# A Mamba-2 scan of 128-token blocks, rewritten in 64-token chunks with small tiles on TensorE

## The chip, the cores and the metric

The kernel runs on one Trainium2 chip, on all eight cores. Each core handles one of eight images by itself and no core talks to another. The metric is the device time of the slowest core in microseconds (us), as the median over runs.

## The reference

For one image x of 64 x 64 positions and 384 channels (4096 tokens), with 12 heads of 64 channels and a state of 16:

```python
zxbcdt = xf @ W_in                       # z 768, x 768, B 16, C 16, dt 12
dt = softplus(zxbcdt[..., -12:] + dt_bias)
xBC = silu(depthwise_conv3x3(xBC) + b_conv)
y, _ = ssd_minimal_discrete(x_inner * dt[..., None], A * dt, B, C, 64)
y = y + x_inner * D_param                # per head
y = layernorm(y) * gamma + beta
y = (y * silu(z)) @ W_out
```

`ssd_minimal_discrete` is the chunked form of a linear recurrence. Inside a chunk, token l takes from token s the product C_l . B_s times exp(sum of A*dt between them) times x_s*dt_s, for s up to l. Between chunks a state of 16 x 64 per head is carried, decayed by the chunk's total. The result does not depend on the length of the chunk. Around this stand a group norm and a residual ahead, and a second layer of box sums behind, both untouched by the change.

## The kernel before

**Tiling.** A core walks over 8 tiles of 512 tokens (`TILES`, `t`), each of 4 slots of 128 tokens (`SUBS`, `i`; `s = 4 * t + i`). The five engines run programs of their own (`@block.tensor` is PE, `vector` DVE, `scalar` ACT, `gpsimd` POOL, `sync` the DMA queue). `walk_scan` calls each engine's `slot` once per slot, and the order in which a `slot` is written is the order in which its engine executes. Engines wait for each other through counting semaphores. Nothing but these written orders decides what stands ahead of what.

**A slot before the change.** PE turns the convolved x of 128 tokens (L707, six transposes) and B and C (L708, L712) into the PSUM tensor `turned`. It sums the decays of four heads at a time into the two banks of `ring` (L734, three groups), from `a_tri`, which POOL masks ahead of it (L437). ACT turns the sums into exponentials in `mix`, and DVE multiplies them by the masked C.B product `bc_m` (L1333). PE transposes the scaled C (L742, copied by ACT as `cs`), and the previous slot's normed y (L585). Then it adds up y in the banks of `y_sums`: D*x as a product with a diagonal matrix (`direct`, L680), the state's part (`of_state`, L685), and the part inside the block, head by head (`mixed`, L692). The last product is the block's contribution to the state (L772), which DVE masks (`gained`, L1346) and adds (L1350), and which ACT spreads over a block-diagonal `state_diag` (`spread_state`).

**Work that shares the slot.** Between these stand the projections: x of the next tile (`in_proj`, L522), z (`z_proj`, L563), and the output (`out_proj`, L576), in `middle()` and `late(part)`. Slots 0 and 2 of a tile carry z, slots 1 and 3 carry the output; slot 2 has the short `bc_proj` (L539) in place of two `in_proj`. DVE runs the 3x3 convolution of the next tile as single taps (L1145), laid over the slot by the table `CONV_PARTS[i][0..3]` in four parts: ahead of `bc_m`, ahead of `mix`, behind `mix`, and behind that. `bc_conv` is the convolution of B and C, nine dependent small operations (L1188, L1191).

**What the chain names.** All work of ACT goes through one helper, so it stands under L853. ACT loads one function table for Exp and another for Silu in each slot.

A matmul of float32 operands is issued as two instructions in the trace, so counts there are twice those of the code; transposes and products of float32r operands count once.

## Time and profile before

| what | value |
|---|---|
| median of 3 runs | 902.89 us (902.62 to 903.26) |
| profiled execution | 903.7 us, span of the slowest core 901.8 us |
| PE busy | 820.6 us, 91% |
| DVE busy | 716.5 us, 79% |
| ACT busy | 554.8 us, 62% |
| POOL busy | 255.5 us, 28% |

The span is read in three stretches: about 98 us of group norm, first projections and setup, then the 32 slots, then the second layer. One tile of four slots takes 82.8 us in the middle of the run. Busy shares are averages; which engine sets the pace in a slot is read from the chain and the windows.

### The profile page before, as it was taken

The numbers are of one execution on the slowest core, as the hardware profiler recorded it, in microseconds if no ns is written. First come the engines' busy times: TensorE is split into PE (matmuls) and PEld (weight loads), VectorE is DVE, ScalarE is ACT, GpSimd is POOL, SyncE is SP. The second block draws the span as 40 slices with busy tenths as digits, with TensorE's granted clock in tenths as the row PEclk, the third lists the DMA queues.
The fourth block names the chain that finished last, engine by engine and source line by source line (L and its number), as shares of the span: only waits on it lengthen the run. The fifth ranks groups of instructions, "written<-read, shape, count | busy, mean of one in ns | idle before, by whom it ended". The sixth has DMA issues, their size and how long they took to land.

```text
span 901.8 us, 15169 instructions; the slowest of 8 cores (896.1 to 901.8 us)
## 1 busy us (share of the span) xinstructions
PE 820.6 (91%) x5726; PEld 701.2 (78%) x5726; DVE 716.5 (79%) x1165; ACT 554.8 (62%) x1086; POOL 255.5 (28%) x342
## 2 busy tenths in 40 slices
PE   0499699999999999999999999999998997699996
PEld 0254478888888888888888888888877887599995
DVE  4789489898989898988989898989786532389896
ACT  0352668657766767576577667675665552288885
POOL 2106522222322222222223222222223200055655
PEclk9999699999999999999999999999999998699999
DMA  8600000000000000000000000000000000011111
GB/s 261 218 1 1 0 1 1 1 18 2 19 18 1 19 1 19 1 19 1 19 1 19 18 1 20 1 18 1 19 1 18 19 2 22 17 45 62 54 55 69
DMA packets 17623, 24.42 MB, mean 27 GB/s; under 512 B 2800, under 2 KB 14096, under 8 KB 17168
## 3 DMA queue, kind: packets, MB, share of 16 engines
q1 hardware_dynamic: 17552, 23.46, 8.0%
q8 instruction: 46, 0.75, 0.3%
q14 instruction: 25, 0.20, 0.1%
HBM read 17.16 MB, written 6.29 MB: 26 GB/s over the span
## 4 chain that ended last, share of the span: by engine, by line
PE 74%; issue 9%; DVE 8%; POOL 4%; ACT 3%; DMA 2%; SPq 1%; DVEq 0%; POOLq 0%; ACTq 0%
PE proj L576 11%; PE proj L522 9%; PE proj L563 9%; PE y_sums L692 8%; PE turned L813 5%; PE ring L734 3%; PE y_sums L680 3%; PE y_sums L685 3%; DVE conv_out L1145 3%; PE ring L823 3%; PE y_sums L823 2%; POOL a_tri L437 2%; PE proj L509 2%; PE ring L772 2%; PE turned L707 2%
## 5 line engine op out<-in xcount | busy, mean ns | idle before, releaser
L1145 DVE SCALAR_TENSOR_TENSOR conv_out<-conv_in,w_conv,conv_out 128x512 f32<-128x512 f32 x336 | 248.5, 801 | 0.0
L437 POOL TENSOR_SCALAR_AFFINE_SELECT a_tri<-a_hi 128x512 fp32r<-128x512 f32 x96 | 65.3, 680 | 472.2 <-PE ring L734 472.2
L576 PE MATMUL proj<-gate,w_out 128*128 128x256 f32 x540 | 125.5, 382 | 0.0
L692 PEld LDWEIGHTS y_sums<-x_dt,mix 128*128 128x128 f32 x768 | 97.6, 191 | 17.0 <-DVE mix L1333 8.8
L576 PEld LDWEIGHTS proj<-gate,w_out 128*128 128x128 f32 x540 | 100.2, 190 | 12.9
L692 PE MATMUL y_sums<-x_dt,mix 128*128 128x64 f32 x768 | 96.7, 269 | 4.5 <-DVE mix L1333 4.5
L853 ACT ACT_TABLE_LOAD x66 | 84.7, 1283 | 2.5 <-PEq L1475 1.3
L1346 DVE TENSOR_TENSOR gained<-ring,pair_mask 96x256 f32<-96x256 f32 x32 | 13.4, 418 | 90.7 <-PE ring L772 90.7
L853 ACT ACTIVATE gate<-proj 128x512 f32<-128x512 f32 x48 | 28.4, 592 | 88.8 <-PE proj L563 88.8
L437 POOL TENSOR_SCALAR_AFFINE_SELECT a_tri<-a_lo 128x512 fp32r<-128x512 f32 x96 | 76.7, 799 | 0.0
L853 ACT ACTIVATE mix<-ring 128x512 f32<-128x512 f32 x96 | 53.7, 592 | 30.2 <-PE ring L734 30.2
L853 ACT ACTIVATE y_affine<-turned,chan 128x128 f32<-128x128 f32 x192 | 70.2, 462 | 3.1 <-PE turned L585 3.1
L1333 DVE TENSOR_TENSOR mix<-mix,bc_m 128x512 f32<-128x512 f32 x96 | 63.1, 707 | 3.5 <-ACT mix L853 3.2
L734 PE MATMUL ring<-a_tri,after_r 128*128 128x512 f32 x192 | 58.6, 414 | 7.4 <-ACT mix L853 5.5
L853 ACT ACTIVATE cs<-ring 96x256 f32<-96x256 f32 x32 | 12.2, 381 | 68.1 <-PE ring L742 68.1
L563 PE MATMUL proj<-xz_hi,w_z_hi 128*128 128x256 f32 x288 | 54.0, 296 | 0.0
L813 PE MATMUL turned<-xres,conv_out 128*128 128x128 f32 x384 | 49.7, 281 | 0.4 <-ACT conv_out L853 0.4
L563 PE MATMUL proj<-xz_hi,w_z_lo 128*128 128x256 f32 x288 | 49.7, 280 | 0.0
L563 PE MATMUL proj<-xz_lo,w_z_hi 128*128 128x256 f32 x288 | 49.6, 280 | 0.0
L853 ACT ACTIVATE conv_out<-proj 128x384 f32<-128x384 f32 x86 | 36.3, 493 | 20.1 <-PE proj L804 20.1
L680 PEld LDWEIGHTS y_sums<-d_diag,conv_out 128*128 128x128 f32 x384 | 46.9, 191 | 1.9
L734 PEld LDWEIGHTS ring<-a_tri,after_r 128*128 128x128 f32 x192 | 32.3, 191 | 20.3 <-ACT mix L853 11.7
(175 smaller groups left out, 1802.8 us busy)
## 6 DMA issues: line engine op xcount, KB each, us to landing
xb<-in_x SPq DMA_DIRECT2D x8, 768.0 KB, 13.4
xres<-in_x SPq DMA_DIRECT2D x16, 384.0 KB, 3.3
out<-gate SPq DMA_DIRECT2D x32, 192.0 KB, 1.9
gate<-in_w_xbc SPq DMA_DIRECT2D x1, 1152.0 KB, 9.4
conv_out<-in_w_z SPq DMA_DIRECT2D x1, 1152.0 KB, 8.9
w_out<-in_w_out SPq DMA_DIRECT2D x1, 1152.0 KB, 10.4
xres<-in_band_c SPq DMA_DIRECT2D x1, 220.5 KB, 2.7
mix<-in_to_group SPq DMA_DIRECT2D x2, 48.0 KB, 7.7
```

Of the source, the lines that this page charges most:

```text
L437: e.affine_select(a_tri[:, n % 2, part].rearrange("p (h l) -> p h l", h=HG), a.unsqueeze(2).to_broadcast([P, HG, P]), pattern=[[0, HG], [1 ...
L522: mm = e.matmul(proj_of(tile, c)[:], w[:, k, c * P:(c + 1) * P], x[:, k], start=(n == 0 and k == 0), stop=(n == len(parts) - 1 and k == KC ...
L563: mm = e.matmul(proj[1][:, c * HALF:(c + 1) * HALF], w[:, k, (2 * q + c) * P:(2 * q + c + 1) * P], x[:, k], start=(n == 0 and k == 0), sto ...
L576: mm = e.matmul(proj[1][:, n * HALF:(n + 1) * HALF], w_out[:, k, m * P:(m + 1) * P], gate[:, h, k], start=(k == 0), stop=(k == ZC - 1))
L680: return e.matmul(y_sums[:, c // KC, (c % KC) * P:(c % KC + 1) * P], conv_out[:, u, c, tok], d_diag[:, c], start=(c % KC == 0), stop=False ...
L692: return e.matmul(y_sums[:, h // (HEADS // 2), at:at + HD], mix[:, h // HG, (h % HG) * P:(h % HG + 1) * P], x_dt[:, i % 2, h * HD:(h + 1) ...
L734: mm = e.matmul(ring[j % 2], after_r[:], a_tri[:, (s * NG + j) % 2, part], start=(part == 0), stop=(part == 1))
L813: mm = e.matmul(turned[:, n, k * P:(k + 1) * P], src[:, i % 2, k * P:(k + 1) * P], band, start=True, stop=True)
L823: mm = e.matmul(l1_sums(i)[:, n, BAND_LO[k]:BAND_HI[k]], src[:, i % 2, k * P:(k + 1) * P], band_c[:, k, 0:BAND_HI[k] - BAND_LO[k]], start= ...
L853: return e.activation(out, in_, func, **kw)
L1145: e.scalar_tensor_tensor(out=acc, in0=conv_in[:, c, dy:ROWS + dy, dx:dx + W], scalar=w_conv[:, c, tap:tap + 1], in1=acc, op0=ALU.mult, op1 ...
L1333: e.tensor_tensor(v, v, bc_m[:].unsqueeze(1).to_broadcast([P, HG, P]), ALU.mult).then_inc(mix_ready, 1)
```

## The change

- **Chunks.** `CK = 64`. The decays inside 128 tokens are cut into two chunks of 64, one on partitions 0 to 63 and one on 64 to 127. All 12 heads then fit into 768 columns (`CH`), 384 in each bank of `ring`. `a_tri` and `mix` become one buffer of 768 columns per part and slot.
- **POOL.** `mask_decays` runs once per slot: two tensor_tensor products of 128x768 with the mask `upto_rel`, in place of six affine selections of 128x512.
- **PE.** `mixed` issues, per head, two products of 64x64 tiles on the diagonal of the array, in two different banks. `of_state` issues two products of 64 tokens each. The state's product splits over the two chunks. These small tiles stand in one run at the end of the slot, behind an unsplit `late()`. `direct` becomes six transposes of `x_d`. B's transpose and C's selection use the whole array.
- **ACT.** One exponential of 768 columns in place of three of 512. Six operations make `x_d` = D*x. `y_norm` moves ahead. `spread_state` covers two states and moves behind `y_scale`.
- **DVE.** One `mix` product, a `gained` of twice the width and two state updates in two places: `state[:, 1]` behind `gained`, `state[:, 0]` later, behind the spread. In `CONV_PARTS`, taps and `bc_conv` of part 0 go to part 1, behind x*dt.

```diff
 CONV_PARTS = [
     [[], [(0, 0, 4)], [(0, 4, 10)], [(0, 10, 14)]],
-    [[(0, 14, TPP), (1, 0, 3)], [(1, 3, 6)], [(1, 6, 10)], [(1, 10, 12)]],
+    [[], [(0, 14, TPP), (1, 0, 6)], [(1, 6, 10)], [(1, 10, 12)]],
     [[], [(1, 12, TPP), (2, 0, 2)], [(2, 2, 7)], [(2, 7, 10)]],
-    [[(BCP, 0, TAPS)], [(2, 10, 13)], [(2, 13, TPP)], []],
+    [[], [(BCP, 0, TAPS), (2, 10, 13)], [(2, 13, TPP)], []],
 ]
...
             def mask_decays(n):
-                e.wait_ge(decay_summed, START + n - 1)
+                e.wait_ge(decay_summed, START + n)
                 for part, src in enumerate((a_hi[:].bitcast(F32), a_lo[:])):
-                    a = src[:, n * HG:(n + 1) * HG]
-                    e.affine_select(a_tri[:, n % 2, part].rearrange("p (h l) -> p h l", h=HG),
-                                    a.unsqueeze(2).to_broadcast([P, HG, P]), pattern=[[0, HG], [1, P]], base=0,
-                                    channel_multiplier=-1, compare_op=ALU.is_ge, fill=0.0).then_inc(a_tri_ready, 1)
+                    a = src[:, n * HEADS:(n + 1) * HEADS]
+                    e.tensor_tensor(a_tri[:, part].rearrange("p (h l) -> p h l", h=HEADS),
+                                    a.unsqueeze(2).to_broadcast([P, HEADS, CK]),
+                                    upto_rel[:].unsqueeze(1).to_broadcast([P, HEADS, CK]), ALU.mult).then_inc(a_tri_ready, 1)
...
                 def direct(c):
-                    return e.matmul(y_sums[:, c // KC, (c % KC) * P:(c % KC + 1) * P], conv_out[:, u, c, tok], d_diag[:, c],
+                    return e.matmul(y_sums[:, c // KC, (c % KC) * P:(c % KC + 1) * P], x_d[:, c], ident[:], is_transpose=True,
                                     start=(c % KC == 0), stop=False, skip_group_check=True)
                 def of_state(j):
-                    return e.matmul(y_sums[:, j, 0:HB], cs[:, j], state_diag[:, j], start=False, stop=False, skip_group_check=True)
+                    for c in range(2):
+                        own = slice(c * CK, (c + 1) * CK)
+                        mm = e.matmul(y_sums[own, j, 0:HB], cs[:, j, own], state_diag[:, c, j], start=False, stop=True,
+                                      tile_position=(0, c * CK), skip_group_check=True)
                 def mixed(h):
+                    for c in range(2):
+                        k = (h + c) % 2 * (HEADS // 2) + h // 2
+                        own = slice(c * CK, (c + 1) * CK)
+                        at = (k % (HEADS // 2)) * HD
+                        e.matmul(y_sums[own, k // (HEADS // 2), at:at + HD], mix[own, s % 2, k * CK:(k + 1) * CK],
+                                 x_dt[own, i % 2, k * HD:(k + 1) * HD], start=False,
+                                 stop=False, tile_position=(c * CK, c * CK), skip_group_check=True)
...
+                e.wait_ge(decay_exps_ready, s + 1)
+                for j in range(SJ):
+                    for g in range(PAIR_GROUPS):
+                        pair = j * PAIR_GROUPS + g
+                        for c in range(2):
+                            own = slice(c * CK, (c + 1) * CK)
+                            mm = e.matmul(ring[c][g * Q:(g + 1) * Q, j * P:(j + 1) * P], bc_scaled[own, 0, pair * Q:(pair + 1) * Q],
+                                          x_dt[own, i % 2, pair * P:(pair + 1) * P], start=True, stop=True,
+                                          tile_position=(c * CK, g * Q), skip_group_check=True)
+                mm.then_inc(state_product, 1)
                 if not first:
+                    e.wait_ge(cs_stored, s + 1)
                     y_transpose(s - 1)
...
-                for h in range(0, HG):
-                    mixed(h)
-                late(0)
-                for h in range(HG, 2 * HG):
-                    mixed(h)
-                late(1)
-                for h in range(2 * HG, HEADS):
-                    mm = mixed(h)
+                mm.then_inc(x_d_turned, 1)
+                late()
+                e.wait_ge(mix_ready, s + 1)
+                for h in range(HEADS):
+                    mixed(h)
+                e.wait_ge(state_spread, s + 1)
                 for j in range(SJ):
-                    of_state(j)
+                    mm = of_state(j)
                 mm.then_inc(y_summed, 1)
```

PE in slot 0 of a tile, from the decay sums on (`ring<-a_tri`); `proj<-x_hi`, `x_lo` are `in_proj`, `proj<-xz_hi`, `xz_lo` are `z_proj`, `ring` or `turned<-ident,bc_scaled` is C's transpose. Before:

```order
L734 MATMUL ring<-a_tri,after_r 128x512 x4
L522 MATMUL proj<-x_hi,w_xbc_hi 128x512 x3
L522 MATMUL proj<-x_lo,w_xbc_hi 128x512 x3
L522 MATMUL proj<-x_hi,w_xbc_lo 128x512 x3
L734 MATMUL ring<-a_tri,after_r 128x512 x2
L563 MATMUL proj<-xz_hi,w_z_hi 128x256 x3
L563 MATMUL proj<-xz_lo,w_z_hi 128x256 x3
L563 MATMUL proj<-xz_hi,w_z_lo 128x256 x3
L563 MATMUL proj<-xz_hi,w_z_hi 128x256 x3
L563 MATMUL proj<-xz_lo,w_z_hi 128x256 x3
L563 MATMUL proj<-xz_hi,w_z_lo 128x256 x3
L742 MATMUL ring<-ident,bc_scaled 96x128 x2
```

After:

```order
L724 MATMUL ring<-a_tri,after_r 128x384 x4
L522 MATMUL proj<-x_hi,w_xbc_hi 128x512 x3
L522 MATMUL proj<-x_lo,w_xbc_hi 128x512 x3
L522 MATMUL proj<-x_hi,w_xbc_lo 128x512 x3
L559 MATMUL proj<-xz_hi,w_z_hi 128x256 x3
L559 MATMUL proj<-xz_lo,w_z_hi 128x256 x3
L559 MATMUL proj<-xz_hi,w_z_lo 128x256 x3
L559 MATMUL proj<-xz_hi,w_z_hi 128x256 x3
L559 MATMUL proj<-xz_lo,w_z_hi 128x256 x3
L559 MATMUL proj<-xz_hi,w_z_lo 128x256 x3
L735 MATMUL turned<-ident,bc_scaled 96x128 x2
L743 MATMUL ring<-x_dt,bc_scaled 32x128 x12
```

The decays stand in one group of four matmuls of 384 columns ahead of `in_proj`, where a third group stood behind it, and the state's product (L743) has come in behind C's transpose. In both kernels the next row is the six transposes of y, which after the change wait for `cs` as well.

PE at the end of the same slot, from D*x on. Before:

```order
L680 MATMUL y_sums<-d_diag,conv_out 128x128 x6
L685 MATMUL y_sums<-state_diag,cs 128x384 x2
L692 MATMUL y_sums<-x_dt,mix 128x64 x4
L563 MATMUL proj<-xz_hi,w_z_hi 128x256 x3
L563 MATMUL proj<-xz_lo,w_z_hi 128x256 x3
L563 MATMUL proj<-xz_hi,w_z_lo 128x256 x3
L692 MATMUL y_sums<-x_dt,mix 128x64 x4
L563 MATMUL proj<-xz_hi,w_z_hi 128x256 x3
L563 MATMUL proj<-xz_lo,w_z_hi 128x256 x3
L563 MATMUL proj<-xz_hi,w_z_lo 128x256 x3
L692 MATMUL y_sums<-x_dt,mix 128x64 x4
L772 MATMUL ring<-x_dt,bc_scaled 32x128 x6
```

After:

```order
L672 MATMUL y_sums<-ident,x_d 128x128 x6
L559 MATMUL proj<-xz_hi,w_z_hi 128x256 x3
L559 MATMUL proj<-xz_lo,w_z_hi 128x256 x3
L559 MATMUL proj<-xz_hi,w_z_lo 128x256 x3
L559 MATMUL proj<-xz_hi,w_z_hi 128x256 x3
L559 MATMUL proj<-xz_lo,w_z_hi 128x256 x3
L559 MATMUL proj<-xz_hi,w_z_lo 128x256 x3
L689 MATMUL y_sums<-x_dt,mix 64x64 x24
L679 MATMUL y_sums<-state_diag,cs 64x384 x4
L704 MATMUL turned<-ident,conv_out 128x128 x6
L705 MATMUL turned<-ident,bc 128x32
L710 MATMUL turned<-cz,bc 64x64 x2
```

The projection z is no longer cut in two, the 24 head products (L689) and the four of the state (L679) follow each other, and the state's product (L772) has gone from the slot's end. The next rows of both are the next slot's.

ACT in slot 0 of a tile, from the copy of C on; `y_affine` is `y_scale`, `gate` is the silu of z, `state_diag` is the spread. Before:

```order
L853 ACTIVATE conv_out<-conv_in,w_conv 128x512 x2
L853 ACTIVATE mix<-ring 128x512 x2
L853 ACTIVATE conv_in<-conv_in 128x132
L853 ACTIVATE conv_in<-proj 128x8x64
L853 ACTIVATE mix<-ring 128x512
L853 ACTIVATE y<-y_sums,ln_rs 128x768
L853 ACTIVATE cs<-ring 96x256
L853 ACTIVATE state_diag<-state 32x2x128 x3
L853 ACTIVATE conv_out<-conv_in,w_conv 128x512
L853 ACT_TABLE_LOAD
L853 ACTIVATE table_probe<-minus_half 128x1
L853 ACTIVATE gate<-proj 128x512
```

After:

```order
L844 ACTIVATE mix<-ring 128x768
L844 ACTIVATE y<-y_sums,ln_rs 128x768
L844 ACTIVATE conv_out<-conv_in,w_conv 128x512 x2
L844 ACTIVATE conv_in<-conv_in 128x132
L844 ACTIVATE conv_in<-proj 128x8x64
L844 ACTIVATE x_d<-conv_out,d_chan 128x128 x6
L844 ACTIVATE cs<-turned 96x256
L844 ACTIVATE conv_out<-conv_in,w_conv 128x512
L844 ACT_TABLE_LOAD
L844 ACTIVATE table_probe<-minus_half 128x1
L844 ACTIVATE gate<-proj 128x512
L844 ACTIVATE y_affine<-turned,chan 128x128 x6
```

The norm of y goes ahead, `x_d` is new and stands ahead of `cs`, and `state_diag` goes behind the table load, the gate and `y_affine`.

## Rows read from the trace of the kernel before

**Rows 1.** Windows of four slots: us, busy PE, PEld, DVE, ACT, POOL, clock, DMA, GB/s.

```profile
429.20:447.40 18.20, 18.20 (x134) 16.02 (x130) 17.22 (x31) 13.22 (x27) 4.72 (x8) 1.00 0.09 23
447.40:471.20 23.80, 23.80 (x151) 20.60 (x148) 19.42 (x34) 16.04 (x30) 5.94 (x8) 1.00 0.00 1
471.20:487.80 16.60, 15.92 (x140) 13.14 (x137) 16.30 (x29) 11.17 (x22) 4.75 (x8) 1.00 0.08 25
487.80:512.00 24.20, 24.20 (x160) 20.77 (x157) 19.89 (x40) 15.57 (x30) 4.62 (x8) 1.00 0.01 2
```

**Rows 2.** Chain that ended last, slot 0 of a tile: start, us.

```profile
346.17 0.35 PE ring L548 x8
346.51 0.81 PE turned L707 x6
347.32 0.33 PE turned L708 x2
347.65 0.30 PE turned L712 x2
347.96 1.13 PE ring L734 x4
349.09 2.10 PE proj L522 x9
351.19 0.46 PE ring L734 x2
351.64 2.14 PE proj L563 x18
...
354.00 0.66 PE turned L585 x6
...
356.76 1.34 PE y_sums L680 x12
358.10 1.29 PE y_sums L685 x4
359.39 0.84 PE y_sums L692 x8
...
364.15 0.57 PE ring L772 x12
```

**Rows 3.** PE groups, one row: busy, mean ns, idle before.

```profile
L539 PE MATMUL proj<-xb,w_bc 128*32 128x256 f32 x186 | 12.0, 383 | 0.0
```

**Rows 4.** DVE groups of two SBUF inputs, by form.

```profile
L1333 DVE TENSOR_TENSOR mix<-mix,bc_m 128x512 f32<-128x512 f32 x96 | 63.2, 708 | 3.5 <-ACT mix L853 3.2
L1168 DVE TENSOR_TENSOR gate<-gate,y_affine 128x768 f32<-128x768 f32 x32 | 30.3, 947 | 7.2 <-ACT y_affine L853 7.2
```

**Rows 5.** POOL group of the one tensor_tensor of 768 columns.

```profile
L429 POOL TENSOR_TENSOR d_diag<-ident,d_chan 128x768 f32<-128x768 f32 x1 | 1.6, 1557 | 6.2 <-DMA w_out<-in_w_out 6.2
```

**Rows 6.** POOL, line L448 by itself: duration ns min/median/max.

```profile
L448 POOL TENSOR_TENSOR conv_out<-conv_out,x_dt x8: 1260/1307/11205, 66.0 to 93.8; 128x512 f32<-128x512 f32 x8
```

**Rows 7.** ACT groups by form.

```profile
L853 ACT ACT_TABLE_LOAD x66 | 84.7, 1283 | 2.5 <-PEq L1475 1.3
L853 ACT ACTIVATE y_affine<-turned,chan 128x128 f32<-128x128 f32 x192 | 70.5, 466 | 3.0 <-PE turned L585 3.0
L853 ACT ACTIVATE state_diag<-state 32x256 f32<-32x256 f32 x96 | 39.5, 411 | 0.7
L853 ACT ACTIVATE conv_out<-conv_in,w_conv 128x512 f32<-128x512 f32 x46 | 32.4, 722 | 0.9
L853 ACT ACTIVATE y<-y_sums,ln_rs 128x768 f32<-128x768 f32 x32 | 31.9, 997 | 8.2 <-POOL ln_rs L424 8.2
L853 ACT ACTIVATE conv_in<-proj 128x512 f32<-128x512 f32 x48 | 28.8, 600 | 17.8 <-PE proj L522 10.9 <-PE proj L509 5.8
L853 ACT ACTIVATE x_hi<-xb 128x1536 fp32r<-128x1536 f32 x7 | 10.6, 1515 | 3.3 <-DVE xb L1218 3.3
L853 ACT ACTIVATE conv_out<-ident,w_conv 128x128 f32<-128x128 f32 x18 | 5.5, 388 | 0.7 <-PE turned L608 0.7
```

More of the change, by code:

```diff
@@ L50 @@
 NG = HEADS // HG
+CK = P // 2
+CH = HEADS * CK
 Q = 32
@@ L458, in slot @@
                 if s + 1 < NSUB:
-                    for j in range(2):
-                        mask_decays((s + 1) * NG + j)
+                    mask_decays(s + 1)
             walk_scan(slot)
@@ L611, in sum_decays @@
             def sum_decays():
-                for mask, bank in ((upto[:], y_sums[:, 0]), (after, y_sums[:, 1]), (ones, ring[0])):
+                for mask, bank in ((upto[:], y_sums[:, 0]), (after, y_sums[:, 1]), (ones[:, 0], ring[0][0:SG]), (ones[:, 1], ring[1][0:SG])):
                     e.matmul(bank[:, 0:NSUB * HEADS], mask, a_dt, start=True, stop=True).then_inc(a_summed, 1)
@@ L715, in slot @@
+                mm.then_inc(x_transposed, 1)
                 if i % 2 == 1:
                     z_proj(t, i // 2, 2, t * 4 if i == 3 or top else t * 4 - 2)
-                for j in range(NG):
-                    if s == 0 and j == 0:
-                        e.wait_ge(w_z_lo_ready, 1)
-                    if j == 0:
-                        e.wait_ge(state_gain, s)
-                    if j == 1:
-                        e.wait_ge(cs_stored, s)
-                    if j == 2:
-                        if chunks == (BC,):
-                            bc_proj(t + off)
-                        elif chunks:
-                            in_proj(t + off, chunks[0])
-                        e.wait_ge(decay_exps_ready, s * NG + 1)
-                    e.wait_ge(a_tri_ready, (s * NG + j) * 2 + 2)
+                if first:
+                    e.wait_ge(w_z_lo_ready, 1)
@@ L733, in slot @@
+                e.wait_ge(state_gain, s)
+                e.wait_ge(a_tri_ready, s * 2 + 2)
+                for n in range(2):
                     for part in range(2):
-                        mm = e.matmul(ring[j % 2], after_r[:], a_tri[:, (s * NG + j) % 2, part], start=(part == 0),
+                        mm = e.matmul(ring[n][:, 0:HB], after_r[:], a_tri[:, part, n * HB:(n + 1) * HB], start=(part == 0),
                                       stop=(part == 1))
-                    mm.then_inc(decay_summed, 1)
+                mm.then_inc(decay_summed, 1)
@@ L995, in _ @@
                     ).then_inc(state_decays_ready, 1)
-            e.wait_ge(a_summed, 3)
-            act(e_total, ring[0][0:SG, 0:NSUB * HEADS], ACT.Exp).then_inc(state_decays_ready, 1)
+            for c in range(2):
+                e.wait_ge(a_summed, 3 + c)
+                act(e_total[c], ring[c][0:SG, 0:NSUB * HEADS], ACT.Exp).then_inc(state_decays_ready, 1)
             products(6, TAPS)
@@ L1021, in slot @@
                     store_c(t)
+                if s > 1:
+                    e.wait_ge(y_summed, START + s - 1)
+                e.wait_ge(decay_summed, START + s + 1)
+                act(mix[:, s % 2].rearrange("p (n m) -> p n m", n=2), ring_banks[:, :, 0:HB], ACT.Exp).then_inc(decay_exps_ready, 1)
                 e.wait_ge(y_summed, START + s)
+                if not first:
+                    y_norm(s - 1)
                 if i == 0 and left and not first:
@@ L1025, in slot @@
                         first_tap(t + 1, c)
-                for j in range(NG):
-                    e.wait_ge(decay_summed, START + s * NG + j + 1)
-                    act(mix[:, j], ring[j % 2], ACT.Exp).then_inc(decay_exps_ready, 1)
-                    if j == 1 and chunks == (BC,):
-                        store_bc(t + off)
-                    elif j == 1 and chunks:
-                        store_xbc(t + off, chunks[0], True)
-                if not first:
-                    y_norm(s - 1)
+                if chunks == (BC,):
+                    store_bc(t + off)
+                elif chunks:
+                    store_xbc(t + off, chunks[0], True)
+                if first:
+                    e.wait_ge(late_consts_loaded, 16 * len(LATE_CONSTS))
+                e.wait_ge(silu_done, (t + 1) * SILUS_PER_TILE)
+                e.wait_ge(x_d_turned, START + s)
+                for c in range(ZC):
+                    a = act(x_d[:, c], conv_out[:, u, c, i * P:(i + 1) * P], ACT.Identity, scale=d_chan[:, c:c + 1])
+                a.then_inc(x_d_ready, 1)
                 store_cs(s)
-                spread_state(s)
                 if chunks and i < 2:
@@ L1048, in slot @@
                     x_high(t + 2)
+                spread_state(s)
                 if len(chunks) > 1:
```

184 lines of the change are left out of this document (85 added, 99 removed).

## The prediction

> **What bounds the kernel now.** I read the windows of one tile first. PE is busy for the whole of slots 0, 1 and 3, and in slot 2 for 15.92 of 16.60 us [rows 1]. DVE follows closely, with 17.22 of 18.20 us in slot 0 and 16.30 of 16.60 in slot 2, and it has about 4 us free in each of the odd slots. ACT has 5 to 9 us free in every slot, POOL over 11. The granted clock is 1.00 in all four, the upper level of 2.4 GHz, so nothing is to be had from it. Then I read the chain: it runs through PE operation after operation, and each step's length is the real cost of a piece, since the mean of a single matmul overlaps with the next [rows 2]. So a microsecond off PE's list counts, until something that is late by itself takes over. The 32 slots are 8 tiles of 82.80 us. Outside them the change touches only a few setup operations.
>
> **The change on PE, piece by piece.** In each slot, with PE's times from slot 0 of one tile [rows 2]:
> - Decay sums: six matmuls of 512 columns take 1.13 + 0.46 us in slot 0 [rows 2], the pair giving 0.23 each. Four of 384 columns take 4 x 0.23 x 0.75 = 0.69. The 1.13 holds 0.2 us of waiting, which I take to fall in slot 0 and slot 2 only. Gain 0.69 in odd slots, 0.90 in even ones.
> - D*x: 1.34 us become six transposes such as those of y, 0.66. Gain 0.68.
> - Transposes, B and C: 0.81 + 0.33 + 0.30 = 1.44 now [rows 2]. B and C cost 0.3 for two instructions because a small tile follows a full array; six transposes without such a neighbour take 0.66, B on the whole array 0.21 (two of 105 ns, as the eight instructions of a head group take 0.84), C with four small instructions 0.38. Sum 1.25, gain 0.19. C's selection once per tile goes from 0.35 to 0.21.
> - State's product: 12 instructions of a 128x32 tile take 0.57. After, 24. Bounds: 0.6 if the six tiles run at once and only issuing costs, 1.25 if each instruction keeps its 47.5 ns and a switch is added. I take 0.90, near the middle, since the tiles double too. Loss 0.33.
> - State's part of y: 4 instructions of 384 columns take 1.29, 0.32 each. After, 8 on two column tiles. If the two run at once the sum is the same and a switch of tiles adds 0.2; if they don't, it is 2.6. The 24 instructions of 256 columns of `bc_proj` on four column tiles take 0.065 each [rows 3], where a full-array instruction of 384 columns takes 0.32, which is 0.21 for 256. That is more than three at a time. So 1.50, loss 0.21.
> - Heads: 24 instructions at 105 ns, 2.52 in all. After, 48 instructions with 64 weight columns and half the rows. The 105 ns are not the 64 columns that stream, since D*x with 128 streamed columns takes about as long (1.34/12 = 0.11); they are the weights. Half as many weight columns give 53 ns, or 2.5 us, if the loads of the two tiles follow each other, and 1.3 if they overlap. If nothing overlaps, 48 x 105 ns are 5.0. C's selection, 8 instructions on four diagonal tiles, takes 44 ns each with the switch [rows 2]. I take 2.40. Gain 0.12.
>
> The Trainium skill, TensorE: Matmul & The Clock Gate, section LDWEIGHTS, says that a weight load lasts as long as its columns at 1.2 GHz whatever the rows; for 64 columns that is an estimate of 53 ns, and the sum would be by it the one above. The skill's TensorEngine Tiling, section Performance Considerations, puts about 60 cycles of overhead on each matmul; by that the heads come out at an estimate of 1.2 us, 1.2 less than my sum.
>
> Net, an odd slot loses 0.69 + 0.68 + 0.19 + 0.12 - 0.33 - 0.21 = 1.14 us of PE, an even one 1.35, and slot 0 another 0.1 because z is no longer cut. C's selection gives 0.14 per tile.
>
> **What waits instead.** Two of ACT's chains become longer than PE's. ACT's new work in a slot: one exponential of 768 columns, 1.0 like y's [rows 7], for three of 512; six `x_d`, at 5.5/18 = 0.31 each, 1.85; and a spread of twice the columns, 0.41 to about 0.63 each, 1.9 for three.
> - Slot 0: the transposes of y now wait for `cs`, and `cs` stands behind exponential 1.0, y 1.0, two first taps 1.4, halo and store 0.9 and `x_d` 1.85. The copy itself, a third of y's columns, is 0.4. That is 6.6 us after the decay sums. PE wants it after `in_proj` 2.10, z 2.14, C's transpose 0.2 and the state's product 0.9, 5.4 us. A stall of about 1.1.
> - Slot 3 into 0: behind the state update of slot 3, ACT still spreads (1.9), stores 0.9 and makes three silus (1.7), then loads Exp (1.3) and copies C. These 5.8 us and the copy are a chain that starts only when DVE has the state, with `gained` late in a slot that DVE enters behind time. PE, whose list in slot 3 ends near 22.7 us, wants the silus at once and C's copy 1.1 later. Bounds: nothing, since ACT has 24.2 - 15.6 = 8.6 us free there now [rows 1], and 1.7, the load and the copy in full. I take 0.7, somewhat under the middle.
> - Slot 2: `state_diag` is wanted at 12.5 us, and ACT reaches it at 1.9 (PE's start to the decay sums) + 1.0 + 1.0 + 0.4 (B and C) + 1.85 + 0.4 + 1.4 (table) + 0.6 (gate) + 2.2 (`y_affine`, 70.5/192 x 6) + 1.5 (`x_hi`) + 1.9 = 14.2. With `of_state` 1.5 the slot ends at 15.8, against 14.4 if PE's list alone counted. Gain 0.8 instead of 2.2.
>
> DVE: `mix` goes from 3 x 0.66 = 1.98 to 0.95 [rows 4]; `gained` twice as wide costs 0.3, two more state updates 0.6, the mask is 0.1 shorter. -0.2 per slot, 72.8 to 72.0 per tile. Moving the taps behind x*dt costs nothing while `mix`, wanted only after `late()`, hides them: in slot 3 `bc_conv` and three taps stand ahead of it. My estimate is that what DVE does up to `mix` is two thirds of its 19.89 us of that slot [rows 1], 13 us, and 16 with a late start, where the heads begin near 22.7 - 1.5 - 2.4 = 18.8. If that cover were gone, each microsecond of DVE there would be one of PE. POOL's masks are two tensor_tensor of 1.56 [rows 5], 3.1 us per slot where POOL is busy for 4.6 to 5.9 now [rows 1], and wanted a slot later: hidden.
>
> **The sum.** Per tile: slot 0 -1.45 + 1.8 (both stalls) = +0.35; slot 1 -1.14; slot 2 -0.8; slot 3 -1.14 - 0.14 = -1.28. Together -2.9, to 79.9. Seven tiles: -20.1. The last tile has no convolution and no `in_proj`, so PE's gain of 5.2 less about 1.0 of `cs` stall in each even slot: -3.2. Two more small operations in the setup: +1. Together -22.3 from the profiled execution's 903.7, 881.4. The median of the runs is 0.8 below the profiled one: **880.5**.
>
> **Rivals.**
> 1. *DVE becomes the bound through the port it shares with POOL* (this ends on the other side). POOL's product of two SBUF tensors was held up for 11.2 us by a stream of DVE taps, where it needs 1.3 [rows 6]. The same quarrel can go the other way: each mask operation holds DVE's taps for its whole length. At the rate of that row's median (1.307 x 1.5) two masks are 3.9 us per slot, 15.6 per tile. If DVE paid for all of it, 72.0 + 15.6 = 87.6 per tile against 82.8 now: 903.7 + 7 x 4.8 - 3 = 934. It decides where DVE pays over 10.8 per tile, 2.7 per slot; then no gain is left. Against it: in even slots the masks fall on DVE's reads of PSUM, and in odd ones there are 4 us of idle. The Trainium skill, SBUF — State Buffer, section Who interferes with whom, has this rule: a DVE instruction with two SBUF inputs and a GpSimd instruction that reads SBUF lock each other out for a whole instruction, and the first to come wins; the 11.2 us agree. Chance 0.12.
> 2. *The small tiles don't overlap.* Heads 5.0 and state's part 2.6 add 3.7 us to PE in each slot: 903.7 - 22 + 8 x 3 x 3.7 + 8 x 2.3 = 989; with only the state's part serial, +1.1 in all four slots, 881 + 35 = 916. Slot 2 has 2.3 in the first sum because ACT's wait there covers the rest. For it: nothing in the trace shows 64x64 tiles. Against it: 44, 47.5 and 65 ns per instruction on smaller tiles [rows 2, 3]. Chance 0.08.
> 3. *The weight loads of the two tiles overlap and ACT is early enough.* Heads 1.3 instead of 2.4 gives 1.1 in slots 0 and 1 (slots 2 and 3 end with ACT), and half of the 1.8 in slot 0 another 0.9: 8 x 3.1 = 25 less, 856. Chance 0.15.
> 4. *The forecast:* PE's list shortens and ACT's chains take part of it back, with the stalls off by half either way: 868 to 895. Chance 0.60. The remaining 0.05 is a mixture of 1 and 4 that ends within 0.2% of before, which is about what a measurement of this kernel can tell from no change.
>
> The range leaves out the lower half of rival 3 and nearly all of 1 and 2: 862 to 904. Faster 0.79, same 0.05, slower 0.16.
>
> **What the changed profile would show.** Right: a tile of about 80 us; D*x in 0.66 and decays in 0.7 on the chain; 48 head instructions at 45 to 55 ns; PE waiting for ACT at the transposes of y in slot 0 (1 us) and at the state's part in slot 2 (near 2 us), behind `cs` and `state_diag`. Wrong: DVE busy in all slots with taps over 0.9 us beside POOL's masks, or masks of 5 us and PE waiting for `a_tri`; head instructions at 100 ns; no wait for `cs`. What would upset the number most is the heads' price: 10 ns more per instruction are 0.48 us in each of three slots of a tile, 11.5 us in all.

## The result, and the profile after

The changed kernel takes 849.24 us (median of its runs), the kernel before 902.75: a ratio of 0.9404, with a 95% interval of 0.9386 to 0.9423. The prediction was 880.5 us with a range of 862 to 904, so it has the sign and misses the time by 31 us, outside its range. In some runs TensorE's clock was lower on a part of the chip; such runs are left out, and where hardly any other was left, the cores outside that part are compared by their spans (843.9 to 847.2 us for the changed kernel).

First what each engine does and which engine the chain of waits runs through, from the page of the changed kernel (busy time, share of the span, instructions; then the chain's shares):

```profile
PE 747.4 (88%) x6768; PEld 616.9 (73%) x6768; DVE 724.7 (86%) x1167; ACT 603.4 (71%) x1215; POOL 217.9 (26%) x213
...
PE 53%; DVE 20%; ACT 16%; issue 6%; DMA 2%; POOL 1%; SPq 1%; DVEq 0%; POOLq 0%; ACTq 0%
```

The same two lines of the kernel before:

```profile
PE 820.6 (91%) x5726; PEld 701.2 (78%) x5726; DVE 716.5 (79%) x1165; ACT 554.8 (62%) x1086; POOL 255.5 (28%) x342
...
PE 74%; issue 9%; DVE 8%; POOL 4%; ACT 3%; DMA 2%; SPq 1%; DVEq 0%; POOLq 0%; ACTq 0%
```

PE has lost 73 us of work and the kernel 54. PE's share of the chain has fallen from 74% to 53%, and DVE, whose busy time has hardly moved, stands in it with 20% instead of 8%. The windows of the four slots of one tile (0, 1, 2, 3) say where, in the columns of [rows 1]:

```profile
327.92:345.45 17.53, 16.24 (x167) 13.59 (x168) 15.61 (x30) 15.87 (x33) 3.65 (x4) 1.00 0.08 25
345.45:366.88 21.43, 21.43 (x184) 17.78 (x184) 21.29 (x36) 15.76 (x32) 4.25 (x4) 1.00 0.00 1
366.88:382.07 15.19, 13.45 (x171) 10.53 (x171) 15.02 (x27) 14.53 (x29) 4.08 (x4) 1.00 0.09 27
382.07:404.43 22.36, 21.74 (x184) 17.81 (x182) 21.94 (x43) 15.83 (x33) 3.59 (x4) 1.00 0.01 2
```

The tile is 76.5 us long, where it was 82.8. The odd slots, in which DVE had 4 us of room [rows 1], are now full of DVE too: 21.29 of 21.43 and 21.94 of 22.36 us. The clock is at its upper level in all four, as before.

Then the prices, from the chain of the changed kernel (start, duration, what), from slot 0 into slot 2; it answers to [rows 2]:

```profile
336.41 0.28 ACT cs L844
336.68 0.04 issue
336.73 0.87 PE turned L578 x6
...
339.71 0.66 PE y_sums L672 x6
...
342.47 1.55 PE y_sums L689 x48
344.01 1.44 PE y_sums L679 x8
345.45 0.81 PE turned L704 x6
346.26 0.14 PE turned L705 x2
346.40 0.26 PE turned L710 x4
...
348.96 0.69 PE ring L724 x4
...
357.15 0.58 PE ring L743 x24
...
367.83 0.26 PE turned L710 x4
368.09 0.90 PE ring L724 x4
```

Read against the forecast: D*x (L672) 0.66 as predicted; the state's part (L679) 1.44 for 1.50; transposes, B and C (L704, L705, L710) 1.21 for 1.25; decays (L724) 0.69 as predicted behind the projection, but 0.90 directly behind the small tiles of C in slots 0 and 2, so the 0.2 us I had called waiting stays. (In slot 1 z's 18 projections stand directly behind C's small tiles, and they too take 2.30 us there for 2.10 in slot 0.) The 48 head instructions (L689) take 1.55 us, 32 ns each, where I had 2.40, and the 24 of the state's product (L743) 0.58, where I had 0.90.

How slot 2 goes over into slot 3 on that chain:

```profile
372.72 0.23 PE turned L735 x2
...
373.38 1.28 ACT L844
...
374.88 0.48 ACT gate L844
375.36 2.09 ACT y_affine L844 x6
377.45 0.61 ACT x_hi L844
...
379.95 0.63 ACT state_diag L844
...
380.60 0.60 ACT gate L844
...
381.24 1.75 DVE x_lo L1110
...
384.38 1.99 DVE conv_out L1145 x3
```

PE hands over to ACT, ACT (table load, gate, `y_affine`, the high part of x, the spread of the state) to DVE, and DVE keeps the chain nearly to the end of slot 3.

Where the 54.6 us between the two profiled executions (903.7 and 849.0) come from is read from C's selection, which PE issues once per tile. Its first and last start were 98.0 and 674.8 us, and are 96.8 and 634.8: seven tiles went from a mean of 82.40 to 76.86 us, 38.8 in all. The rest is 1.2 ahead of them and 14.6 behind, in the last tile with the tail.

### The profile page after: what moved, and what is told of

It is laid out like the page before. It is cut to its first block, busy times and chain, and to the rows that moved or that the text cites. A ratio compares the mean times of both kernels' runs of the same rounds, so it can differ in the third digit from the quotient of the medians.

```text
span 847.2 us, 17216 instructions; the slowest of 8 cores (843.9 to 847.2 us)
## 1 busy us (share of the span) xinstructions
PE 747.4 (88%) x6768; PEld 616.9 (73%) x6768; DVE 724.7 (86%) x1167; ACT 603.4 (71%) x1215; POOL 217.9 (26%) x213
## 4 chain that ended last, share of the span: by engine, by line
PE 53%; DVE 20%; ACT 16%; issue 6%; DMA 2%; POOL 1%; SPq 1%; DVEq 0%; POOLq 0%; ACTq 0%
PE proj L570 8%; PE proj L559 6%; DVE conv_out L1145 6%; PE turned L804 5%; PE proj L522 5%; DVE bc_acc L1191 3%; PE y_sums L689 3%; PE y_sums L679 3%; PE ring L814 3%; ACT state_diag L844 3%; PE y_sums L814 3%; ACT conv_out L844 2%; ACT L844 2%; PE ring L724 2%; ACT y_affine L844 2%
## 5 line engine op out<-in xcount | busy, mean ns | idle before, releaser
L1145 DVE SCALAR_TENSOR_TENSOR conv_out<-conv_in,w_conv,conv_out 128x512 f32<-128x512 f32 x336 | 258.6, 834 | 10.4 <-ACT conv_out L844 10.4
L844 ACT ACTIVATE state_diag<-state 32x512 f32<-32x512 f32 x96 | 59.9, 624 | 12.3 <-DVE state L1340 11.6
L844 ACT ACTIVATE x_d<-conv_out,d_chan 128x128 f32<-128x128 f32 x192 | 59.3, 392 | 0.0
L679 PE MATMUL y_sums<-state_diag,cs 96*64 96x384 f32 x256 | 48.4, 499 | 10.2 <-ACT state_diag L844 10.2
L440 POOL TENSOR_TENSOR a_tri<-a_lo,upto_rel 128x768 fp32r<-128x768 f32 x32 | 54.8, 1714 | 0.0
L440 POOL TENSOR_TENSOR a_tri<-a_hi,upto_rel 128x768 fp32r<-128x768 f32 x32 | 49.0, 1530 | 21.5 <-PE ring L724 21.5
L689 PEld LDWEIGHTS y_sums<-x_dt,mix 64*64 64x64 f32 x1536 | 47.5, 135 | 7.6 <-issue 5.5
L689 PE MATMUL y_sums<-x_dt,mix 64*64 64x64 f32 x1536 | 51.9, 221 | 0.0
L559 PEld LDWEIGHTS proj<-xz_hi,w_z_hi 128*128 128x128 f32 x288 | 40.8, 188 | 11.1 <-issue 9.4
L804 PEld LDWEIGHTS turned<-xres,conv_out 128*128 128x128 f32 x384 | 47.4, 199 | 0.8 <-issue 0.8
L559 PEld LDWEIGHTS proj<-xz_lo,w_z_hi 128*128 128x128 f32 x288 | 40.6, 188 | 0.0
```

What stands on the lines that cost most here:

```text
L440: e.tensor_tensor(a_tri[:, part].rearrange("p (h l) -> p h l", h=HEADS), a.unsqueeze(2).to_broadcast([P, HEADS, CK]), upto_rel[:].unsqueez ...
L559: mm = e.matmul(proj[1][:, c * HALF:(c + 1) * HALF], w[:, k, (2 * q + c) * P:(2 * q + c + 1) * P], x[:, k], start=(n == 0 and k == 0), sto ...
L679: mm = e.matmul(y_sums[own, j, 0:HB], cs[:, j, own], state_diag[:, c, j], start=False, stop=True, tile_position=(0, c * CK), skip_group_ch ...
L689: e.matmul(y_sums[own, k // (HEADS // 2), at:at + HD], mix[own, s % 2, k * CK:(k + 1) * CK], x_dt[own, i % 2, k * HD:(k + 1) * HD], start= ...
L804: mm = e.matmul(turned[:, n, k * P:(k + 1) * P], src[:, i % 2, k * P:(k + 1) * P], band, start=True, stop=True)
L844: return e.activation(out, in_, func, **kw)
```

## The experiments

Each kernel below is the changed kernel with the edit shown, or the kernel before where it says so. "Tile" is the mean length of seven tiles on core 0, from the first and last start of C's selection: 82.40 us before, 76.86 changed. "Middle tile" is the mean of the five of them that leave out the first and the seventh: 82.76 us before, 76.50 changed. In these five the granted clock is 1.00 (in the other runs too, unless said), and the cores agree within 0.1 us; in the first and the seventh tile it differs from core to core (the changed kernel's seventh tile took 77.4 us at 0.96 on core 0 and 74.5 at 1.00 on core 5), so small effects are read from the middle tile.

**Do the small tiles run beside each other?** Heads in two runs, one for each diagonal tile:

```
-                for h in range(HEADS):
-                    mixed(h)
+                for c in range(2):
+                    for h in range(HEADS):
+                        mixed(h, c)
```

> One edit in the changed kernel: the 24 heads of each slot are still 48 matmuls of a weight load each, but all 24 of the upper diagonal tile (rows and columns 0 to 63) come first and then the 24 of the lower one, where the changed kernel alternates between the two tiles. Theory (overlap): the 32 ns per matmul in the changed kernel (1.55 us for the 48) come from work in one tile running beside work in the other, so that tile by tile each of them costs about what a lone small tile cost in the kernel before, 105 ns per head, of which at least half (53 ns) stays: the 48 take 2.5 us or more, each slot about 1 us longer, 22 to 32 us in all, 871 to 881 us. Rival (small operands): each small matmul is short because it has 64 rows to load and 64 columns to stream, whatever its neighbour is: the 48 stay at 1.5 to 1.6 us and the time within 0.3% of the changed kernel, 847 to 852 us.

In its chain:

```profile
349.46 2.76 PE y_sums L688 x48
352.23 1.44 PE y_sums L679 x8
```

The same 48 instructions take 2.76 us, 57 ns each, not 1.55: the overlap theory holds. (The tile's rows are halved as well as its columns, so this run does not say which of the two makes 57 ns of the 105.) Four cores at the upper clock have spans of 866.8 to 869.8 us, some 22 longer than the changed kernel's, and a tile takes 79.31 us. That is 2.45 more per tile for 4 x 1.21 more on PE, which fits a slot 2 that ends with ACT anyway and a DVE that had been level elsewhere.

**The same for the state's product**, tile row by tile row:

```
-                for j in range(SJ):
-                    for g in range(PAIR_GROUPS):
-                        for c in range(2):
+                for c in range(2):
+                    for j in range(SJ):
+                        for g in range(PAIR_GROUPS):
```

> One edit in the changed kernel: the 24 matmuls of the state's product run tile by tile in another order, all 12 of the upper 64 tokens and then all 12 of the lower 64 tokens, where the changed kernel alternates between the two. Theory (overlap): the 24 ns per matmul (0.58 us for the 24) need a neighbour in another tile row; in this order four column tiles of one tile row still follow each other, so if only the column tiles count they stay at 0.58 us, and if the tile row must change they go to 0.9 us or more, +0.3 us per slot, +10 us, 859 us. Rival (small operands): 0.58 us in either order, within 0.3%, 847 to 852 us.

It is 0.9419 of the kernel before (0.937 to 0.9468), the tile 76.93, the middle tile 76.54. The chain has `358.13 0.60 PE ring L743 x24`, 0.60 us in place of 0.58. The neighbours still differ in their column tile, so this order does not take the overlap away, and it doesn't tell whether size or neighbour makes them short.

**Does GpSimd's work reach VectorE?** The masks of each slot written twice:

```
+                for again in (True, False):
                     for part, src in enumerate((a_hi[:].bitcast(F32), a_lo[:])):
                         ...
+                    if again:
+                        e.wait_ge(twice_masked, n * 2 + 2)
```

> One edit in the changed kernel: GpSimd writes the pair of decay masks of each slot twice, one after the other (the first pair is overwritten by the same values), so its work goes from about 3.3 to 6.5 us per slot. Theory (GpSimd and the port it shares with VectorE do not bind): the masks have most of a slot of 15 to 22 us for themselves, VectorE's own instructions stay as long as they are, and the time moves by under 1%, up to 857 us. Rival (my first rival, contention): GpSimd gets ahead only where VectorE pauses, so another 3.2 us of work per slot lengthens VectorE's groups or makes the decay sums wait for the masks, over 1 us per slot, 880 us or more.

It takes 918.28 us, 1.0164 of the kernel before (1.0131 to 1.0196): my theory falls, the rival holds. DVE's taps by form, in the changed kernel and then here (times executed, busy, mean ns, idle before):

```profile
L1145 DVE SCALAR_TENSOR_TENSOR conv_out<-conv_in,w_conv,conv_out 128x512 f32<-128x512 f32 x336 | 258.6, 834 | 10.4 <-ACT conv_out L844 10.4
L1191 DVE SCALAR_TENSOR_TENSOR bc_acc<-bc_in,w_conv,bc_acc 128x128 f32<-128x128 f32 x64 | 31.4, 490 | 2.3
```

```profile
L1150 DVE SCALAR_TENSOR_TENSOR conv_out<-conv_in,w_conv,conv_out 128x512 f32<-128x512 f32 x336 | 306.3, 975 | 10.0 <-ACT conv_out L849 10.0
L1196 DVE SCALAR_TENSOR_TENSOR bc_acc<-bc_in,w_conv,bc_acc 128x128 f32<-128x128 f32 x64 | 49.3, 770 | 2.3
...
L442 POOL TENSOR_TENSOR a_tri<-a_lo,upto_rel 128x768 fp32r<-128x768 f32 x64 | 111.8, 1746 | 0.0
L442 POOL TENSOR_TENSOR a_tri<-a_hi,upto_rel 128x768 fp32r<-128x768 f32 x64 | 103.1, 1611 | 17.4 <-PE ring L729 14.9
```

Another 111 us of POOL's masks (214.9 for 54.8 + 49.0) lengthen these two groups of DVE by 47.7 and 17.9 us, 65.6 together, so DVE pays about 0.6 us for each further microsecond of POOL. The median tap of 512 columns stays at 742 ns in both kernels, and single ones take up to 1.97 and 1.99 us: most taps are untouched, and the mean rises through those that are held up. And the kernel pays what DVE pays, as a middle tile shows:

```profile
404.40:480.90 76.50, 72.88 (x700) 59.74 (x700) 73.84 (x133) 61.99 (x124) 15.56 (x16) 1.00 0.04 12
```

```profile
355.90:441.40 85.50, 77.63 (x700) 62.63 (x700) 82.88 (x133) 62.36 (x125) 29.37 (x24) 0.94 0.04 11
```

DVE is busy 9.0 us more (82.88 for 73.84) and the tile is 9.0 us longer. The granted clock is lower here too, 0.94, but PE has 8 us free in this tile; where the clock fell to 0.83, on the same core, the tile took 86.8 us, so a smaller part of the 918 us is the clock's. The mean tile grows by 8.9 to 85.80. The Trainium skill, SBUF — State Buffer, section Who interferes with whom, states that a VectorE instruction with two SBUF inputs contends with a GpSimd instruction that reads SBUF, as taps and masks do; these rows agree (834 to 975 ns). What the first pair of masks costs by itself was not tried.

**Is VectorE the limit of the changed kernel?** Six taps per tile on one row of 16:

```
+                    rows = 1 if pair == 2 and 7 <= n < 13 else ROWS
+                    e.scalar_tensor_tensor(out=acc[:, 0:rows], in0=conv_in[:, c, dy:rows + dy, dx:dx + W],
```

> The changed kernel with work left out on VectorE alone: six taps per tile of the last pair of channels work on one of their 16 rows (that part of the convolution is wrong), the instructions and their waits are all there. It takes about 0.7 us from each, 4 us from the 72 us that VectorE has per tile. Theory (VectorE has come level with TensorE): a tile takes 76.5 us because VectorE is full, and becomes 2 to 3 us shorter, until TensorE's own 73.4 us bind: 829 to 836 us. Rival (TensorE and its waits for ScalarE alone set the tile): VectorE's shorter list changes nothing, 846 to 850 us.

It takes 838.47 us, 0.9278 of the kernel before (0.9266 to 0.929), the tile 74.94, the middle tile 75.16. A tap on one row still takes 277 ns, and the full ones that are left go from 834 to 846, so DVE loses 2.7 us per tile (71.15 busy for 73.84) and not the 4 that I had reckoned. The middle tile gives 1.3 of them; the mean gives 1.9, most of the difference from a seventh tile of 71.5 us at clock 1.00, where the changed kernel's 77.4 had 0.96. The chain is PE's again:

```profile
PE 74%; ACT 13%; issue 4%; SPq 3%; DVE 2%; POOL 1%; DMA 1%; DVEq 0%; POOLq 0%; ACTq 0%
```

PE's two waits for ACT are left, for `cs` (10.1 us in all) and for the spread (8.8). The theory holds in kind, though the gain is 11 us where 13 to 20 were expected.

**Does ScalarE's late `cs` cost what PE waits for it?**

```
                 for c in range(ZC):
+                    if c == ZC // 2 and i == 0:
+                        store_cs(s)
                     a = act(x_d[:, c], ...)
                 ...
-                store_cs(s)
+                if i:
+                    store_cs(s)
```

> One edit in the changed kernel: in slot 0 of each tile ScalarE stores cs (0.28 us) between its third and fourth copy of D*x, where it stood behind all six; TensorE's turning of cs waits for it there. Theory (the wait is on the path that sets the end): the chain of waits passes through ScalarE's copies in slot 0 of every tile, so cs is 0.97 us earlier, the wait of 0.9 us is gone, and each of seven tiles is about 0.9 us shorter: 842 to 844 us. Rival (another engine sets the length of a tile): with 72 of 76.5 us of a tile VectorE has nearly no room, the wait only moves on, and the time stays within 0.2%, 847.5 to 851 us.

It takes 847.8 us, 0.938 of the kernel before (0.9366 to 0.9394), the tile 76.27, the middle tile 76.16. PE's wait for `cs` fell from 10.3 to 4.0 us in all, but the middle tile became only 0.3 us shorter where 0.9 stood to be had (the mean's 0.6 holds a seventh tile of 74.1 us at clock 1.00). Only the tiles' lengths tell that gain from none: the two ratios' intervals overlap, and the time lies at the lower end of the rival's range. Its chain shows why:

```profile
DVE 44%; PE 34%; ACT 10%; issue 7%; DMA 2%; POOL 1%; SPq 1%; DVEq 0%; POOLq 0%; ACTq 0%
```

With this wait gone the chain of this kernel stays in DVE for most of every tile: on core 0 it leaves DVE for about 10 us, from the end of slot 3 on. So 76.2 us is about what DVE's list takes, with that stretch in it.

Both edits together:

> The lighter VectorE of the run beside it (six taps per tile on one of 16 rows, that part of the convolution is wrong) together with cs stored between the third and fourth copy of D*x in slot 0. Theory (cs early gave under 1 us per tile in the unchanged list because VectorE was full, not because the wait costs nothing): here the 0.9 us of the wait come off each tile beside the lighter list, 5 to 7 us below the run with the lighter list alone, 824 to 830 us. Rival (the wait for cs lies beside another wait and costs nothing): within 1 us of the run with the lighter list alone.

837.89 us, 0.927 of the kernel before (0.9258 to 0.9282), the tile 74.81. The total is what the rival says, within 1 us of the lighter list alone. The tiles say otherwise. A first and a middle tile of core 0, the lighter list alone and then with `cs` early:

```profile
97.10:174.40 77.30, 69.96 (x658) 57.20 (x658) 68.77 (x118) 61.11 (x122) 16.00 (x14) 0.89 0.01 1
399.90:475.00 75.10, 72.45 (x702) 59.67 (x700) 71.15 (x132) 61.74 (x125) 15.59 (x16) 1.00 0.04 12
```

```profile
97.70:178.10 80.40, 71.05 (x658) 57.26 (x658) 69.97 (x118) 61.35 (x122) 16.41 (x14) 0.89 0.01 1
401.40:475.80 74.40, 72.64 (x703) 59.75 (x701) 70.82 (x132) 61.83 (x125) 15.42 (x16) 1.00 0.04 12
```

The middle tile is 74.42 us for 75.16, the same on all eight cores. So `cs` early gives 0.7 us per middle tile beside a lighter DVE and 0.3 beside the full one: there the theory holds, with 0.7 for the 0.9 expected. The wait for `cs` shrinks from 10.1 to 3.8 us, and that for the state's spread grows from 8.8 to 10.7. The 3.7 us of the five middle tiles are lost again in the first tile, 3.1 us longer on this core, and behind the last selection, 2.6 us longer (213.9 for 211.3) at a lower granted clock. Other cores of the same execution lose less (core 7: a first tile of 77.6 us, a span of 829.6 for this core's 835.3), but the slowest core sets the time. Why the first tile is longer was not settled.

`cs` early together with the spread ahead of the high part of x in slot 2:

```
+                spread_state(s)
                 if i == 2 and left > 1:
                     x_high(t + 2)
-                spread_state(s)
```

> Two edits in the changed kernel: cs is stored between the third and fourth copy of D*x in slot 0, and in slot 2 ScalarE spreads the state (four copies, 2.5 us) ahead of the high part of x (0.6 us), where it stood behind it. Theory (each wait of TensorE for ScalarE counts): beside the 0.9 us of slot 0, the wait of 1.27 us for the spread state in slot 2 falls by 0.6 us, together 1.5 us in each of seven tiles: 838 to 840 us. Rival (behind slot 2 the chain goes on in VectorE, which takes the low part of x from ScalarE at the same time as before): the second edit gives nothing, the time is that of the first edit alone, 842 to 844 us.

It takes 850.17 us, in a single run, and the middle tile is 76.40, 0.2 longer than with `cs` early alone; both ranges are missed. The wait for the spread fell from 10.6 to 8.1 us, but the low part of x now stands last in front of DVE, which had no time to give:

```profile
382.81 1.49 ACT x_hi L844
384.32 0.04 DVE x_lo L1113
384.36 1.64 issue
```

**Is D\*x by ScalarE worth it?** First undone in the changed kernel:

```
-                    return e.matmul(..., x_d[:, c], ident[:], is_transpose=True, ...)
+                    return e.matmul(..., conv_out[:, u, c, tok], d_diag[:, c], ...)
```

> One part of the change undone in the changed kernel: the D*x term is again six matmuls with a diagonal of D as weights, read straight from the convolution's output, and ScalarE's six copies per slot are gone. Theory (by the rows): TensorE pays 1.34 in place of 0.66 us in each of 32 slots, +22 us; ScalarE gets 1.85 us per slot back, which shortens its waits in slots 0 (0.9 + 0.4), 2 (1.3) and 3 (0.5) of a tile, up to 3 us per tile or -21 us together; net -1 to +0.2 us per slot, 843 to 856 us, with TensorE's waits for ScalarE all but gone. Rival (ScalarE's copies cost nothing): its waits come from the order of its queue and not from its load, they stay, and the time goes up by the full 22 us, 871 us.

Six cores at the upper clock have spans of 845.8 to 849.1 us, the changed kernel 843.9 to 847.2; the tile is 77.03 for 76.86, and the middle tile 76.90 for 76.50. That is in the theory's range. PE's busy time on core 0 is 761.9 us for 747.4, and per tile 0.4 of the 2.7 us that PE's list grows by (4 x 0.68) shows in the length. The wait for `cs` is all but gone (1.3 us in all for 10.3), as expected; the wait for the spread is not (9.5 for 10.2).

Then this part alone in the kernel before:

> One part of the change alone in the kernel before: D*x is six copies of ScalarE (1.85 us per slot) and six transposes on TensorE instead of six matmuls with a diagonal of D. Theory A (TensorE bounds the kernel before): the transposes take 0.66 in place of 1.34 us in each of 32 slots, 22 us less, of which ScalarE's longer queue gives back up to 1 us in slots 0 and 2 of a tile: 883 to 890 us. Theory B (as in the changed kernel, where undoing this part left the undisturbed cores at the same span of 847 us): the 0.68 us per slot come back in full as waits for ScalarE: 900 to 905 us.

It takes 892.92 us, 0.9883 of the kernel before (0.9867 to 0.99), between the two ranges and nearer theory A; the middle tile is 80.68. Of 4 x 0.68 us off PE's list 2.1 arrive there (1.6 in the mean of seven). The rest goes back in slot 2, where PE waits for ACT, as this piece of its chain shows:

```profile
385.43 0.99 ACT y L853
386.41 0.91 ACT x_d L853 x4
...
389.16 0.42 ACT state_diag L853
...
389.72 1.53 PE y_sums L684 x4
```

So the edit is worth 11 us, 2.1 per middle tile, where PE is the bound, and 0.4 per middle tile in the changed kernel, with no difference in the spans that is clear of their spread; the parts of the change don't add.

**The order of VectorE's taps**: the rows of the table for slots 1 and 3 as they were.

```
-    [[], [(0, 14, TPP), (1, 0, 6)], [(1, 6, 10)], [(1, 10, 12)]],
+    [[(0, 14, TPP), (1, 0, 3)], [(1, 3, 6)], [(1, 6, 10)], [(1, 10, 12)]],
...
-    [[], [(BCP, 0, TAPS), (2, 10, 13)], [(2, 13, TPP)], []],
+    [[(BCP, 0, TAPS)], [(2, 10, 13)], [(2, 13, TPP)], []],
```

> One part of the change undone in the changed kernel: the table that places VectorE's convolution work has its old rows for slots 1 and 3, so that seven taps of slot 1 and the nine of C stand ahead of the masked B*C, the scaled B and x*dt, and not behind them. Theory (as the prediction has it: x*dt is not late in slot 3 either way): VectorE's sum of work is the same, and the time stays within 0.5% of the changed kernel, 846 to 853 us. Rival (x*dt becomes late): in slots 1 and 3 x*dt is 4 to 5 us later, which releases the turned sums for TensorE's next transposes and the state's product; TensorE waits 1 us or more in two slots of each tile, 15 us or more: 863 us or above.

851.14 us, 0.9421 of the kernel before (0.9409 to 0.9433), the tile 76.96, the middle tile 77.00. The new table gives 0.5 us per middle tile, next to nothing in the total, as predicted, though with the old one PE does wait for x*dt 8 times, 11.6 us in all: other waits are shorter for it, for `cs` (8.3 for 10.3) and for the spread (8.7 for 10.2) among them.

The changed kernel once more, beside these:

> The changed kernel itself once more, as the measure for the three beside it on the same chip: 847 to 851 us, 0.940 of the kernel before.

It took 848.59 us in a single run, the tile 76.89, the middle tile 76.54.

**What was slow in the last tile of the kernel before?** There, the middle projections ahead of the third pair of decay sums:

```
                         in_proj(t + off, chunks[0])
+                    else:
+                        middle()
...
-                middle()
+                if chunks:
+                    middle()
```

> One edit in the kernel before, in its last tile alone (four slots with no input projection between): the middle part of the projections is issued ahead of the third group of decay sums, where it stood behind it. Theory (the stalls of the last tile): there TensorE waits for GpSimd's masks and for ScalarE's exponentials ahead of the third group, about 1 us in two of the slots and 1.8 us in the other two, which the edit hides behind 2 to 5 us of projections: 4 to 6 us shorter, 897 to 899 us. Rival (the middle part's own inputs are as late, or the wait goes to the state's product behind it): no change, 902 to 904 us.

It takes 905.7 us, 1.0026 of the kernel before (1.0016 to 1.0036): my theory falls. The waits ahead of the third pair (5.6 us in all) are gone, and PE now waits 5.4 us for the normed y, since ScalarE's exponentials and then y start later by the 5 us of projections that were put ahead:

```profile
733.26 5.29 PE proj L576 x24
738.55 0.47 PE ring L736 x2
...
739.54 0.99 ACT y L856
740.58 0.87 PE turned L585 x6
```

## Why the prediction missed, step by step

- **What bounds the kernel before** was right: D\*x alone, taken off PE, made it 11 us shorter.
- **Decay sums, D\*x, transposes with B and C, the state's part of y**: sized within 0.06 us, but for the 0.2 us in the even slots that I took for waiting and that comes back behind a small tile. 0.4 us per tile.
- **Heads, "I take 2.40": the step that failed.** A tile of half the size, one after the other in the same place, did cost about half of the 105 ns: 57. But I took 2.40, near the upper of my two nearer bounds (2.5 and 1.3), though the code alternates between the two tiles, and neighbours in different tiles overlap: 32 ns, 1.55 us. The nearest row that I had, C's selection at 44 ns, gives 2.1 for the 48, and the mean of the two bounds would have given 1.9.
- **State's product, "I take 0.90, near the middle":** 0.58 us, at the lower bound of 0.6, 24 ns each. Twice the instructions cost nothing.
- **Together** these two are 0.85 + 0.32 = 1.17 us too much in slots 0, 1 and 3 of a tile (slot 2 ends with ACT): 3.5 us per tile, 79.9 - 3.5 = 76.4, where the middle tiles measured 76.5. That the two agree so well is partly luck: with a lighter DVE the same list of PE ran a middle tile in 75.2, so DVE, which the sum left out, stands in that number too.
- **Where the 32 us are missing** (881.4 against the profiled 849.0): 18.7 in the seven tiles (-38.8 for -20.1), 11.4 in the last tile with the tail (-14.6 for -3.2), 2.2 ahead of the tiles (-1.2 for +1).
- **The last tile, "-3.2":** it measured near -15. The windows from its C selection to the group norm, before and changed:

```profile
675.03:770.51 95.48, 80.66 (x572) 71.38 (x568) 43.20 (x95) 42.50 (x85) 17.75 (x30) 0.96 0.06 18
```

```profile
634.58:715.07 80.49, 70.07 (x702) 59.40 (x701) 40.40 (x90) 48.06 (x101) 13.12 (x16) 0.97 0.08 20
```

  10.6 us of the 15 are PE's work (80.66 to 70.07), twice my 5.2, for the heads and the state's product again; the other 4.4 are waits (14.8 us before, 10.4 after) where I had added two. PE did wait there for the third pair of decay sums, 5.6 us in all, which the change abolishes, and I overlooked it; a wait of 2.0 for DVE's last `gate` is gone too, and waits for `cs` (1.7) and two small ones (1.4) come in their place. The run in which the 5.6 are hidden in the kernel before shows that this alone gives nothing; which other part of the change keeps the wait for y from coming back was not tried. With all of it corrected the sum comes too low: 880.5 - 25 - 12 = 844. The first and the seventh tile became shorter by 4.1 and 3.4 us only, where the five between gave 6.3 each; in the seventh the granted clock of core 0 was 0.96, for 1.00 before.
- **PE's waits for ACT** came where predicted: `cs` 0.9 us (1.1 predicted), C's copy and the silus 0.9 together (0.7), the spread 1.3. Slot 2 ended after 15.2 us (15.8).
- **DVE at 72.0 per tile** was 1.9 short (windows: 73.9, the taps of 512 columns being 10 us longer in all), and that moving the taps costs nothing was right. But I said of DVE's room only that it covered `mix`. With prices right, PE's list would have come to about DVE's 76.2 us, and DVE is the next limit, which the lighter list shows.
- **Rival 3** named the mechanism that came true for the heads, with 1.3 for 1.55, at a chance of 0.15 and 856 us, half of ACT's waits taken off; those stayed.
- **Rival 1**, the port: it did not decide here (taps 834 ns for 801, 258.6 us for 248.5 in all, a difference that I had at nothing), but the doubled masks show that it is real, at 0.6 us for each further one of POOL's. The word "hidden" beside POOL's masks was right for PE's wait for them and wrong for what they cost DVE.
- **Rival 2**, tiles that don't overlap: false as a whole. Heads in an order that prevents the overlap cost 2.76, not 5.0.

## What to carry to other kernels

Price a small matmul by what stands next to it: where neighbours use different tiles of the array, halving the tile and doubling the count can make a group shorter, so alternate the tiles and take the short price. Once the bound engine is relieved (here PE, by 9%), add up the next engine's list as carefully as the first: D\*x was worth 2.1 us per tile with PE as the bound and 0.4 with DVE level, `cs` early 0.3 with the full list of DVE and 0.7 with the lighter one. Read such small effects from the steady tiles in the middle, since the time of the slowest core can hide them. And a helper engine's idle share says nothing of its price, if its work lengthens that of the engine beside it.

## What the runs showed of the hardware

- 64x64 tiles on the diagonal: 32 ns per weight load with its matmul when two tiles alternate, 57 ns in one tile, 105 ns on the full array [rows 2]. 64x32 tiles: 24 to 25 ns in both orders tried.
- The decay sums, on the full array, take 0.21 us more directly behind small tiles (0.90 us) than behind a projection (0.69 us); 18 projections of z take 0.20 more there (2.30 for 2.10).
- One microsecond more of GpSimd's products of two SBUF tensors adds 0.6 us to VectorE's taps; short taps of 128 columns suffered most, 490 to 770 ns in the mean, those of 512 columns 834 to 975, with a median that stayed at 742.
